# First attention of a two-layer gated block: layer norm of x moved from VectorE to ScalarE and GpSimd

**Profiler page.** One profiled execution on the slowest core, in us unless ns is written; L12 is line 12 of the kernel. 1 busy time (PEld: TensorE's weight loads), 2 busy tenths in 40 slices (PEclk: granted clock), 3 DMA queues, 4 the chain that ended last, 5 costly groups with the idle time before them and its releaser, 6 DMA issues. The chain is left out here.

```text
span 1034.5 us, 27527 instructions
## 1 busy us (share of the span) xinstructions
PE 851.7 (82%) x8550; PEld 677.9 (66%) x8551; DVE 719.7 (70%) x1700; ACT 523.0 (51%) x1088; POOL 437.5 (42%) x560
## 2 busy tenths in 40 slices
PE   0648888888887799699999999999999971079995
PEld 0425555555555477489999999999998871046663
DVE  3648999999997577488878778888887743034442
ACT  1325666666665455276666666666666520023331
POOL 2436666666677222333333333333333413724443
PEclk9869999999999799799999999999999965579998
DMA  5675555555554200000000000000000011222221
GB/s 167 199 164 127 136 136 136 136 136 136 136 139 146 66 0 0 6 11 6 7 7 5 5 5 7 5 5 5 5 2 1 16 68 46 102 65 70 68 67 28
DMA packets 111130, 66.44 MB, mean 64 GB/s; under 512 B 77401, under 2 KB 106844, under 8 KB 110960
## 3 DMA queue, kind: packets, MB, share of 16 engines
q1 hardware_dynamic: 107584, 59.55, 22.6%
q0 software_dynamic: 2784, 6.33, 1.7%
q10 hardware_dynamic: 720, 0.00, 0.0%
HBM read 54.38 MB, written 11.93 MB: 64 GB/s over the span
## 5 line engine op out<-in xcount | busy, mean ns | idle before, releaser
L515 POOL TENSOR_TENSOR b_t<-b_t,rden 128x480 f32<-128x480 f32 x128 | 125.1, 987 | 271.4 <-DVE rden L1194 271.4
L487 POOL TENSOR_TENSOR b_t<-b_t,mx 128x480 f32<-128x480 f32 x128 | 126.1, 986 | 89.5 <-DVE mx L1225 89.1
L964 ACT ACTIVATE b_t<-b_t 128x480 f32<-128x480 f32 x128 | 77.6, 606 | 81.0 <-POOL b_t L487 80.8
L1029 ACT COPY prT<-bank 120x512 f32<-120x512 f32 x128 | 69.0, 590 | 93.9 <-PE bank L762 93.9
L1349 DVE TENSOR_TENSOR b_t<-bank,mx 128x480 f32<-128x480 f32 x128 | 84.2, 658 | 12.8
L1222 DVE TENSOR_TENSOR b_t<-bank,w_t 128x480 f32<-128x480 f32 x128 | 83.5, 653 | 13.6 <-PE bank L618 13.3
L958 ACT COPY prT<-bank 120x512 f32<-120x512 f32 x128 | 71.2, 582 | 32.1 <-PE bank L629 32.0
L1225 DVE TENSOR_REDUCE mx<-b_t 128x4 f32<-128x480 f32 x128 | 83.6, 653 | 4.4
L1346 DVE TENSOR_REDUCE mx<-bank 128x4 f32<-128x480 f32 x128 | 83.1, 649 | 2.7 <-PE bank L743 2.7
L1189 DVE TENSOR_REDUCE den<-b_t 128x4 f32<-128x480 f32 x128 | 82.3, 643 | 2.6 <-ACT b_t L1035 0.5
L1477 DVE TENSOR_TENSOR work<-bank,b_t 128x512 f32<-128x512 f32 x39 | 27.0, 692 | 81.7 <-PE bank L902 81.7
(11 more groups left out here) (211 smaller groups left out, 2044.8 us busy)
## 6 DMA issues: line engine op xcount, KB each, us to landing
w_t<-in_fside_Bx16xSxS SPq DMA_DIRECT2D x128, 240.0 KB, 2.8
sorted_rows<-blank SPq DMA_DIRECT2D x1, 5031.0 KB, 21.9
ctx_tok<-in_ctx SPq DMA_DIRECT2D x64, 60.0 KB, 1.9
work<-sorted_rows SPq DMA_DIRECT2D x39, 65.0 KB, 1.8
work<-sorted_rows SPq DMA_DIRECT2D x39, 64.0 KB, 1.9
rec<-in_x SPq DMA_DIRECT2D x32, 64.0 KB, 2.3
w_t<-in_L_ffn_W SPq DMA_DIRECT2D x1, 2048.0 KB, 8.9
b_t<-in_L_ffn_b SPq DMA_DIRECT2D x1, 2048.0 KB, 7.0
```

The costliest lines, as they stand in the source:

```text
L487: pool.tensor_tensor(s, s, mx[:, par, HB * j:HB * j + HB].unsqueeze(2).to_broadcast([L, HB, S]), ALU.subtract).then_inc(a["shifted"], 1)
L515: pool.tensor_tensor(p, p, rden[:, par, HB * j:HB * j + HB].unsqueeze(2).to_broadcast([L, HB, S]), ALU.mult).then_inc(s["normed"], 1)
L964: act.activation(p, p, ACT.Exp).then_inc(a["exp"], 1)
```

**Starting point.**

| What | Value |
|---|---|
| median of 3 runs | 1036.69 us (1032.86 to 1038.27) |
| profiled execution: its own time, its span | 1036.23 us, 1034.5 us |
| busy in the span: PE, DVE, ACT, POOL | 851.7, 719.7, 523.0, 437.5 us |
| busy in 200 to 300 us of the span (first attention): PE, DVE, ACT, POOL | 86.05, 93.26, 62.64, 68.40 us |
| granted TensorE clock in that stretch | 1.00 |

**Reference program.**

```python
def _layernorm(x, axis=-1, eps=1e-05):
    m = jnp.mean(x, axis=axis, keepdims=True)
    v = jnp.var(x, axis=axis, keepdims=True)
    return (x - m) / jnp.sqrt(v + eps)

# first attention, for every sequence and head
q, k, v = ln(x) @ Wq + bq, ctx @ Wk + bk, ctx @ Wv + bv
scores = q @ k.T * SCALE + attn_bias              # 128 x 120 for each head
scores = jnp.where(mask == 0, -jnp.inf, scores)
x = x + tanh(g_xattn[0]) * ((softmax(scores) @ v) @ Wo + bo)
...
```

**Modification.** VectorE keeps the mean and the variance (now in two buffers) and no longer normalises. GpSimd forms, beside the inverse root, the shift, which is minus the mean times the inverse root, with two more operations on 128 by 1 elements. ScalarE normalises with one activation, between its third exponential and its copy of the transposed rows; the first sequence is normalised after ScalarE's preparation of the weights.

```diff
@@ -157,13 +157,15 @@
         mask_b = sb("mask_b", [L, 2, S], BF16)
         w1_t = sb("w1_t", [128, E * M])
         bias_t = w1_t[:, 0:2 * H * S].rearrange("l (p h s) -> l p h s", p=2, h=H)
-        stats = sb("stats", [128, 6])
+        stats = sb("stats", [128, 2, 6])
         mv = sb("mv", [128, 2, 2])
         stats_all = sb("stats_all", [128, B, 6])
         mean_all = sb("mean_all", [128, B])
         scale_all = sb("scale_all", [128, B])
         tmp_all = sb("tmp_all", [128, 6, B])
         rstd = sb("rstd", [128, 2])
+        shift0 = sb("shift0", [128, 2])
+        nought = sb("nought", [128, 1])
         powers = sb("powers", [128, 3])
         settle = sb("settle", [128, 1])
         xn = sb("xn", [L, 2, D])
@@ -427,7 +429,8 @@
                                pattern=[[-1, 128]], channel_multiplier=1).then_inc(consts_set, 1)
             for n, power in enumerate((0.5, -0.5, LN_EPS)):
                 pool.memset(powers[:, n:n + 1], power).then_inc(powers_set, 1)
-            pool.wait_ge(powers_set, 3)
+            pool.memset(nought[:], 0.0).then_inc(powers_set, 1)
+            pool.wait_ge(powers_set, 4)
             pool.memset(work[0:S, 0:2 * H * VP], 0.0).then_inc(consts_set, 1)
             pool.memset(den_ones[:], 0.0).then_inc(consts_set, 1)
             pool.wait_ge(consts_set, 7)
@@ -455,10 +458,13 @@
 
                 pool.wait_ge(s["stats"], 2 * it + 2)
                 at_least(pool, s["ln"], it - 1)
-                pool.tensor_tensor(rstd[:, par:par + 1], mv[:, par, 1:2], powers[:, 2:3], ALU.add).then_inc(s["rstd"], 1)
-                pool.wait_ge(s["rstd"], 2 * it + 1)
-                pool.tensor_tensor(rstd[:, par:par + 1], rstd[:, par:par + 1], powers[:, 1:2], ALU.pow
-                                   ).then_inc(s["rstd"], 1)
+                r, m = rstd[:, par:par + 1], shift0[:, par:par + 1]
+                pool.tensor_tensor(r, mv[:, par, 1:2], powers[:, 2:3], ALU.add).then_inc(s["rstd"], 1)
+                pool.tensor_tensor(m, nought[:], mv[:, par, 0:1], ALU.subtract).then_inc(s["rstd"], 1)
+                pool.wait_ge(s["rstd"], 4 * it + 1)
+                pool.tensor_tensor(r, r, powers[:, 1:2], ALU.pow).then_inc(s["rstd"], 1)
+                pool.wait_ge(s["rstd"], 4 * it + 3)
+                pool.tensor_tensor(m, m, r, ALU.mult).then_inc(s["rstd"], 1)
 
             def powers_of_var(s, part, with_root):
 
@@ -947,8 +953,17 @@
             act.copy(upT, bank[3][:].rearrange("p (c d) -> p c d", c=FC)).then_inc(prep_a, 1)
             act.mul(downT, bank[4][:].rearrange("p (c d) -> p c d", c=FC), tg[:, 2:3]).then_inc(prep_a, 1)
 
+            def normalise0(k, par):
+
+                act.wait_ge(a["rstd"], 4 * k + 4)
+                at_least(act, a["xcT_pe"], k - 1)
+                act.activation(xn[:, par, :], xs[:, bass.ds(k, 1), :].rearrange("l o d -> l (o d)"), ACT.Identity,
+                               bias=shift0[:, par:par + 1], scale=rstd[:, par:par + 1]).then_inc(a["ln"], 1)
+
+            normalise0(0, 0)
+
             def attn0(it, half, par):
-                nxt, far, prv = it + 1, it + 2, it - 1
+                nxt, far, fur, prv = it + 1, it + 2, it + 3, it - 1
                 npar = 1 - par
 
                 def copy_probs(j):
@@ -990,6 +1005,8 @@
                     copy_probs(3)
                 if live(it, B):
                     exponent(2)
+                if live(fur, B):
+                    normalise0(fur, npar)
                 if live(far, B):
 
                     act.wait_ge(a["xcT_pe"], far + 1)
@@ -1195,19 +1212,12 @@
 
             def row_stats(it, par, s):
 
-                dve.bn_stats(stats[:], xs[:, bass.ds(it, 1), :].rearrange("l o d -> l (o d)")).then_inc(s["stats"], 1)
+                dve.bn_stats(stats[:, par, :], xs[:, bass.ds(it, 1), :].rearrange("l o d -> l (o d)")).then_inc(s["stats"], 1)
 
                 dve.wait_ge(s["stats"], 2 * it + 1)
+                at_least(dve, s["rstd"], 4 * it - 4)
                 dve.memset(settle[:], 0.0)
-                dve.bn_aggr(mv[:, par, :], stats[:]).then_inc(s["stats"], 1)
-
-            def normalise(it, par, s, transposed, ready, scale):
-
-                at_least(dve, s[transposed], it - 1)
-                dve.wait_ge(s["stats"], 2 * it + 2)
-                dve.wait_ge(ready[0], ready[1] * it + ready[1])
-                dve.tensor_scalar(xn[:, par, :], xs[:, bass.ds(it, 1), :].rearrange("l o d -> l (o d)"),
-                                  mv[:, par, 0:1], scale[:, par:par + 1], ALU.subtract, ALU.mult).then_inc(s["ln"], 1)
+                dve.bn_aggr(mv[:, par, :], stats[:, par, :]).then_inc(s["stats"], 1)
 
             def attn0(it, half, par):
                 nxt, fur, prv, old = it + 1, it + 3, it - 1, it - 2
@@ -1235,8 +1245,6 @@
                     additive_mask(nxt, half + par, npar)
                 if live(it, B):
                     add_bias(2)
-                if live(fur, B):
-                    normalise(fur, npar, a, "xcT_pe", (a["rstd"], 2), rstd)
                 if live(it, B):
                     add_bias(3)
                 if live(prv, B):
@@ -1264,7 +1272,6 @@
 
             dve.wait_ge(x0_in[0], 16)
             row_stats(0, 0, a)
-            normalise(0, 0, a, "xcT_pe", (a["rstd"], 2), rstd)
 
 
             dve.wait_ge(w_in, 32)
```

**Forecast.** The prediction took a closed chain of dependences, as long as the 8.36 us turn, as the bound: 0.38 us less 0.05 us over some 30 turns, 10 us, plus 0 to 2 us at the start, forecasting 1046 us (1031 to 1053).

**After the run.** The edit cost 0.84% of the run time.

The changed kernel took 1044.01 us (median of 4 runs, 1043.42 to 1045.02) against 1035.18 us before (now 4 runs, 1032.86 to 1038.27): 1.0084 times as long, with an interval of 1.0053 to 1.0116. The profiled execution took 1043.42 us, with a span of 1041.7 us against 1034.5 us before.

The account below looks back on a forecast made before the run.

Parts of the forecast that it names:

- VectorE's 0.79 us a turn are off the chain: First attention: the normalisation leaving VectorE, 0.79 us a turn, lies beside the closed chain; without it VectorE waits for TensorE.
- GpSimd's two operations add 0.38 us a turn: GpSimd, between its first and second subtraction: the added subtract and multiply, about 0.19 us each, lengthen the chain.
- Some 0.05 us of slack at the reciprocal: VectorE's reciprocal behind TensorE's last products: some 0.05 us of slack a turn, taken off the 0.38 us.
- ScalarE's activation falls into its waits: ScalarE in each turn: the new activation falls into time in which it waits for GpSimd.
- The late load of the third x costs 0 to 2 us: At the start: the load of the third x waits for a later normalisation, put at 0 to 2 us.
- the chain's term: First attention: about 0.38 us a turn less some 0.05 us of slack, over some 30 turns, 10 us.
- what the prediction called no change: Whole kernel: a time within 0.5% of the one before, given a chance of 0.21.

**Why the prediction was right, and which of its terms were not.**

The prediction said that the kernel would be slower by about 10 us, because VectorE's saving lies beside a closed chain of dependences and GpSimd's two new operations lie on it. That chain goes round once in each turn of the first attention: GpSimd's second subtraction of a maximum, the exponential and a copy on ScalarE, products on TensorE, a reciprocal and the next sequence's first maximum on VectorE, GpSimd's first subtraction and the inverse root, and again the second subtraction. The kernel became slower by 8.8 us (1035.18 to 1044.01 us). The main cause is the one named: each turn became 0.22 us longer by what GpSimd does ahead of its second subtraction. Measured from one reciprocal to the next, turns took 8.36 and 8.84 us in alternation before, and 8.58 and 9.06 us after; with GpSimd's two operations alone added to the kernel before, they took 8.58 and 9.06 us too, and the kernel 1045.86 against 1035.22 us. About half of the loss, though, came by a second step, which follows from the first and which the prediction did not have: TensorE waited longer in each turn (1.43 against 1.21 us before its transposes), and in some turns its granted clock fell.

- *VectorE's 0.79 us a turn are off the chain.* Right. With the normalisation merely left out of the kernel before, the turns stayed at 8.36 and 8.84 us and the time at 1034.49 against 1035.22 us; VectorE waited 0.72 us for TensorE ahead of every reciprocal instead. This holds for the place of the normalisation, between VectorE's third and fourth group; between its first and second group 0.14 us more on the same engine lengthened the turn, as told below. The closed sum of the chain was better evidence than VectorE's 93% busy share. The Trainium skill ("Perfetto Trace Analysis", Identifying the Most-Contended Engine) says to take the engine with the highest occupancy first. By that rule work taken from VectorE would have shortened the turn; here the measurement decides against it.
- *GpSimd's two operations add 0.38 us a turn.* Right in kind, too large: it is 0.22 us. From GpSimd's first operation on the variance (the add ahead of the power) to its second subtraction 1.04 us pass, where it was 0.82 us. The step that failed added the lengths of bars. Small operations of GpSimd overlap: each is drawn 0.19 us long, but the next starts 0.14 us after it. The power starts 0.28 us after the add, where it was 0.26 us without the subtract between them, so the subtract cost 0.02 us; the multiply behind the power cost the other 0.20 us. The Trainium skill ("Perfetto Trace Analysis", GPSIMD Engine Instruction) says to time such instructions by the spacing of their starts and not by their drawn length; this trace agrees.
- *Some 0.05 us of slack at the reciprocal take off from that.* There was none to see: the reciprocal starts 0.07 us after TensorE's last products end, before and after the change, and the whole 0.22 us, measured between the add and the second subtraction, came out again in each ordinary turn.
- *ScalarE's activation falls into its waits.* Right. It took 0.48 us, and the turns are as long with ScalarE normalising as with VectorE normalising, once GpSimd's two operations are there: 8.58 and 9.06 us in both. GpSimd waits 0.28 us a turn for it before a later addition to x, at a place with slack.
- *The late load of the third x costs 0 to 2 us.* No loss is to be seen: the first reciprocal started at 68.25 us, and at 68.72 us before.
- *Missed: VectorE's new wait.* The change also added a wait to the row statistics, so that a mean is not overwritten while GpSimd still reads it. It is always satisfied, since what it waits for ended more than a turn earlier, but alone in the kernel before it lengthened the turns to 8.51 and 8.97 us and the time to 1042.11 against 1034.78 us. In the changed kernel it is hidden, because its 0.14 to 0.16 us run beside GpSimd's 0.22 us and both meet at the second subtraction. It showed when GpSimd's part was taken away: with the shift formed behind the second subtraction the turns went back to 8.52 and 9.00 us only, and the time to 1041.27 us.
- *Missed: the clock.* Three of 23 turns in the changed kernel's profile ran to over 10 us, 4.65 us too long in sum. Around the second of them TensorE had been idle for 1.66 of 4 us, and its granted clock was 0.99 in these 4 us, then 0.50 for 3 us, and later 1.00 again. With small matmuls put into TensorE's wait the long turns were gone, the granted clock was 1.00 from 100 to 300 us, and the time was 1038.95 us, 5.1 us less. What picks the turns is not shown: others with as much idle time kept the clock. The Trainium skill ("TensorE: Matmul & The Clock Gate", Part 1) tells of a clock that falls to half when TensorE idles; the trace agrees with the two levels.

So the forecast of 1046 us lies near 1044 us partly by luck, because two errors met: the chain's term was put at 10 us and is worth 5.2 us, and the 5 us of the clock were not in the sum. The 5.2 us are 0.226 us in each of 23 turns of the changed kernel's profile; in the profile of the kernel with the filled wait, in which no turn is long, the same turns take 202.86 us against 197.68 us before, which is 5.2 us again. That kernel's time is only 3.7 us above the kernel before, whose profiled execution was 3.4 us later at the start of these turns, with a granted clock of 0.91 from 80 to 100 us; the kernel before, too, can lose time to the clock. With the turns lengthened by 0.22 us and the clock kept up, as in the kernel with the filled wait, the loss was 0.4%, inside what the prediction called no change.

What is not settled is whether both delays taken off the chain would bring the time back to 1035 us. With the shift formed later and VectorE's wait moved to just ahead of the reciprocal, one of the two alternating turns came back to its old 8.84 us; the other stayed at 8.56 us, with the reciprocal 0.26 instead of 0.07 us behind TensorE's last products, and the time was 1040.36 us. That the moved wait is the cause of these 0.2 us is likely from where it stands, but no run took it away there.

**What to carry to other kernels.**

Before work is moved off the busiest engine, follow one turn from an instruction to its next occurrence through all engines: where that sum equals the turn, an engine can be 93% busy and work taken from it can still give nothing, if that work lies beside the chain, while every operation or wait put on the chain shows, on the same engine too. Look for parallel branches that meet, because the longer one hides the other until it is mended. Where TensorE waits in each turn, a slightly longer wait can cost more than its own length, since the granted clock may fall.

**What the runs showed of the hardware that was not expected.**

- A second wait that is always satisfied, with a value that is worked out from the loop's counter, cost VectorE 0.14 to 0.16 us at each pass where it stood beside another wait between two dependent instructions, though no row counts it as busy. Whether it is the second wait or the working out of its value that costs, no run tells apart.
- GpSimd's operations on 128 by 1 elements overlap: drawn 0.19 us long, the next operation starts 0.14 us after one when it does not depend on it (252.70, 252.84 and 252.98 us in the changed kernel).
- TensorE's clock fell in kernels whose ordinary turns differ from the old ones by only 0.1 to 0.22 us on average: two to four turns of about 10.1 us between 110 and 310 us in each profile of them, none in the profile of the kernel before in that stretch, and none in that of the changed kernel with TensorE's wait filled. Each of them is about 1.5 to 1.65 us longer than its ordinary turn.
- VectorE's normalisation of 128 by 128 elements took 346 to 897 ns in the kernel before, with a median of 793 ns; why was not tried.
